# Cross-attention and quantized FFN on one core: the loads of the opening in another order, and the weight preparation 8 to 16 steps later

### Which function is being tuned?

```python
def reference(x, ctx, gamma, w_gate, w_up, w_down, ln_weight):
    q, kv = layernorm(x), ctx
    qk = einsum('bhdq,bhdl->bhql', q, kv) / sqrt(8)        # 16 batches x 8 heads, 256 x 256
    x = x + gamma * einsum('bhql,bhdl->bhdq', softmax(qk), kv)
    a = layernorm(x)
    h = silu(bit_linear(a, w_gate)) * bit_linear(a, w_up)  # 256 -> 1024
    return x + bit_linear(rms_norm(h, ln_weight), w_down)  # 1024 -> 256
# bit_linear: activations rounded to 8 bits by their row's maximum,
# weights rounded to -1, 0, 1 by the mean of their absolute values
```

### Which lines change?

Tile 0's stacks were loaded in two halves of the heads with a semaphore of their own; they are now loaded whole by the functions of the other tiles. ScalarE issues, ahead of the steps, tile 1's splitting and k stores, the k loads of tiles 0 and 1, w_gate behind tile 1's k stores (it was behind tile 0's first), and w_up behind tile 1's k loads. SyncE issues the q stores and q loads of tiles 0 and 1 there. The clearing of tile 0's `q_stack` moves from VectorE to GpSimd. Steps of the weight preparation move later, as the constants show (w_gate, w_up, w_down in this order).

```diff
-ACT_W, ACT_LATE, ACT_W_DOWN = -4, 29, 32
+ACT_LATE, ACT_W_DOWN = 29, 32
-ACT_WS, PE_W, DVE_W, POOL_WQ, DVE_WQ = (-8, 22, 44), (3, 26, 46), (3, 26, 46), (22, 28, 54), (25, 34, 58)
-WB = {28: 0, 32: 1, 36: 2, 40: 3, 60: 4, 62: 5}
+ACT_WS, PE_W, DVE_W, POOL_WQ, DVE_WQ = (8, 34, 52), (12, 37, 54), (12, 37, 54), (22, 38, 55), (25, 42, 60)
+WB = {28: 0, 32: 1, 44: 2, 48: 3, 62: 4, 66: 5}
...
 # sync
-            for c in range(PARTS):
-                sp.wait_ge((s_p1, s_p2, s_p3)[c], 2)
-                store(sp, 0, 1, c)
-            sp.wait_ge(s_qst[0], PARTS * DMA)
-            sp.wait_ge(s_clear, 2)
-            load_first(sp, 1, 0)
-            load_first(sp, 1, 1)
+            for t in range(2):
+                for c in range(PARTS):
+                    sp.wait_ge((s_p1, s_p2, s_p3)[c], 2 * t + 2)
+                    store(sp, t, 1, c)
+                if t == 0:
+                    load_q(sp, 0)
             sp.wait_ge(s_rows, 1)
             load_ones(sp, 0)
+            load_q(sp, 1)
+            load_ones(sp, 1)
...
 # tensor
-                    if n == 0:
-                        pe.wait_ge(s_first, 2 * PARTS * DMA)
-                    elif i == (0 if t else HALF):
+                    if i == 0:
                         pe.wait_ge(s_stack[t % NBUF], 2 * PARTS * DMA * (t // NBUF + 1))
...
 # scalar
             store(act, 0, 0, 0)
-            load_w(act, 0)
...
             act.activation(q_parts[:, 0, 1, :], rest[:, 1, :], ACT.Copy).then_inc(s_p2, 1)
-            act.wait_ge(s_p3, 2)
-            for c in range(PARTS):
-                act.wait_ge(s_kst[c][0], DMA)
-            act.wait_ge(s_clear, 1)
-            load_first(act, 0, 0)
-            load_first(act, 0, 1)
+            act.wait_ge(s_c[1], DMA)
+            act.activation(k_parts[:, 1, 0, :], c_sb[:, 1, :], ACT.Copy).then_inc(s_p1, 1)
+            act.wait_ge(s_p1, 3)
+            store(act, 1, 0, 0)
+            load_k(act, 0)
+            act.wait_ge(s_xhat, 2)
+            act.activation(q_parts[:, 1, 0, :], xhat[:, 1, :], ACT.Copy).then_inc(s_p1, 1)
+            act.wait_ge(s_r1, 3)
+            act.activation(k_parts[:, 1, 1, :], rest[:, 0, :], ACT.Copy).then_inc(s_p2, 1)
+            act.wait_ge(s_p2, 3)
+            store(act, 1, 0, 1)
+            act.wait_ge(s_r1, 4)
+            act.activation(q_parts[:, 1, 1, :], rest[:, 1, :], ACT.Copy).then_inc(s_p2, 1)
+            act.wait_ge(s_p3, 3)
+            store(act, 1, 0, 2)
+            load_w(act, 0)
+            load_k(act, 1)
+            load_w(act, 1)
...
-                if m == ACT_W:
-                    act.wait_ge(s_first, 2 * PARTS * DMA)
-                    act.wait_ge(s_stack[0], 2 * PARTS * DMA)
-                    load_w(act, 1)
...
 # vector
             third_part(dve, 0, 1)
-            dve.memset(q_stack[:, 0].rearrange("p b l -> p (b l)").bitcast(F32), 0.0).then_inc(s_clear, 1)
...
                 if m == 2 * FIRST:
+                    dve.wait_ge(s_clear, 2)
                     clear_rows(dve, 1)
                     clear_rows(dve, 2)
...
 # gpsimd
             pool.tensor_tensor(rstd[:, 0:1], rstd[:, 0:1], neg_half[:, 0:1], ALU.pow).then_inc(s_rstd, 1)
+            pool.memset(q_stack[:, 0].rearrange("p b l -> p (b l)").bitcast(F32), 0.0).then_inc(s_clear, 1)
```

More of the change, by code:

```diff
@@ L216, in build @@
         s_stack = [sem(f"stack_loaded{i}") for i in range(NBUF)]
-        s_first = sem("first_heads_loaded")
         s_a = sem("a_scores")
@@ L331, in load_k @@
         def load_k(eng, t):
-            if 0 < t < NBUF:
+            if t < NBUF:
                 eng.wait_ge(s_clear, 2 * (t + 1))
@@ L341, in load_q @@
         def load_q(eng, t):
+            if t < NBUF:
+                eng.wait_ge(s_clear, 2 * (t + 1))
             eng.wait_ge(s_qst[t % 2], PARTS * DMA * (t // 2 + 1))
@@ L347, in load_q @@
                               rows).then_inc(s_stack[t % NBUF], DMA)
-        def load_first(eng, k, half):
-            heads = slice(half * HALF, (half + 1) * HALF)
-            done = (s_first, s_stack[0])[half]
-            for c in range(PARTS):
[L354 to L361, removed]
         def load_w(eng, k):
@@ L396, in _ @@
                 t = tile_at(m, SP_STORE)
-                if t:
+                if t is not None and t >= 2:
                     for c in range(PARTS):
@@ L402, in _ @@
                 t = tile_at(m, SP_LOAD)
-                if t:
+                if t is not None and t >= 2:
                     if t >= NBUF:
                         sp.wait_ge(s_b, BH * (t - NBUF + 1))
-                    if t == 1:
-                        sp.wait_ge(s_stack[0], 2 * PARTS * DMA)
                     load_k(sp, t)
@@ L630, in _ @@
                 t = tile_at(m, ACT_QK1)
[L631 to L634, removed]
+                if t is not None and t >= 2:
+                    act.wait_ge(s_kst[0][t % 2], DMA * (t // 2))
+                    act.wait_ge(s_qst[t % 2], PARTS * DMA * (t // 2))
                     act.wait_ge(s_c[min(t, EARLY)], DMA)
@@ L639, in _ @@
                 t = tile_at(m, ACT_QK2)
-                if t:
-                    if t >= 2:
-                        act.wait_ge(s_kst[1][t % 2], DMA * (t // 2))
+                if t is not None and t >= 2:
+                    act.wait_ge(s_kst[1][t % 2], DMA * (t // 2))
                     for k in range(2):
```

### Where does the old version spend its time?

One profiled execution on the slowest core, in us unless ns is written; L12 is line 12 of the kernel. 1 busy time (PEld: TensorE's weight loads), 2 busy tenths in 40 slices (PEclk: granted clock), 3 DMA queues, 4 the chain that ended last, 5 costly groups with the idle time before them and its releaser, 6 DMA issues.

```text
span 210.6 us, 4307 instructions
## 1 busy us (share of the span) xinstructions
PE 156.8 (74%) x1374; PEld 90.5 (43%) x1382; DVE 158.3 (75%) x288; ACT 134.6 (64%) x270; POOL 114.8 (55%) x290
## 2 busy tenths in 40 slices
PE   0003846929799698998989898899989977953864
PEld 0002335615455345654555464556446534422322
DVE  5778974574869599879978997998898893364381
ACT  4106255755677786788688778869777786862331
POOL 4038367028313678658676865875386266276140
PEclk9999975885999999999999999999999999997595
DMA  5935863975213430522243052315000000000000
GB/s 153 268 108 173 247 218 89 387 216 159 52 28 96 134 77 2 185 73 74 68 162 80 28 166 79 89 38 191 27 1 5 29 2 7 25 0 3 25 0 25
DMA packets 15707, 19.95 MB, mean 95 GB/s; under 512 B 2597, under 2 KB 14005, under 8 KB 14677
## 3 DMA queue, kind: packets, MB, share of 16 engines
q1 hardware_dynamic: 11397, 14.43, 22.9%
q10 hardware_dynamic: 4288, 5.24, 7.8%
HBM read 15.20 MB, written 4.19 MB: 92 GB/s over the span
## 4 chain that ended last, share of the span: by engine, by line
PE 27%; POOL 26%; DMA 12%; issue 12%; DVE 9%; ACT 6%; SPq 5%; ACTq 1%; POOLq 1%; DVEq 0%
PE psO L480 6%; POOL hw L323 5%; PE psB L464 5%; DMA w_sb<-in_L_ffn_w_down_dram 5%; PE psA L450 5%; POOL hq L1034 4%; DMA q_stack<-mt 3%; PE psG L586 3%; DVE h L869 3%; PE psG L549 3%; DVE gu L858 2%; ACT th L690 2%; SPq L360 2%; DMA k_scratch<-k_parts 2%; POOL hrms L1017 2%
## 5 line engine op out<-in xcount | busy, mean ns | idle before, releaser
L779 DVE TENSOR_REDUCE mneg<-psA 128x2 f32<-128x512 f32 x128 | 82.3, 679 | 12.4 <-PE psA L450 11.9
L620 ACT ACTIVATE probs<-psB 128x512 f32<-128x512 f32 x128 | 73.1, 596 | 18.4 <-PE psB L464 17.8
L450 PE MATMUL psA<-k_stack,q_stack 120*128 120x256 bf16 x256 | 52.4, 294 | 17.4 <-DMA q_stack<-q_scratch 17.4
L464 PE MATMUL psB<-q_stack,k_stack 128*128 128x256 bf16 x256 | 50.2, 281 | 5.3 <-DMA q_stack<-mt 3.4
L450 PEld LDWEIGHTS psA<-k_stack,q_stack 120*128 120x128 bf16 x256 | 22.8, 104 | 31.9 <-issue 24.7
L480 PE MATMUL psO<-probs,vt 128*32 128x256 f32 x512 | 35.1, 393 | 1.0 <-ACT probs L620 1.0
L464 PEld LDWEIGHTS psB<-q_stack,k_stack 128*128 128x128 bf16 x256 | 22.9, 101 | 18.0 <-ACT probs L620 5.8
L323 POOL TENSOR_TENSOR hw<-h,lnw 128x512 f32<-128x512 f32 x15 | 19.2, 1280 | 19.7 <-DVE h L869 12.0
L480 PEld LDWEIGHTS psO<-probs,vt 128*32 128x32 f32 x512 | 13.5, 110 | 13.8 <-issue 6.8
L858 DVE SCALAR_TENSOR_TENSOR gu<-th,psG 128x512 f32<-128x512 f32 x15 | 10.3, 688 | 9.2 <-ACT th L690 9.2
L690 ACT ACTIVATE th<-psG,tscale 128x512 f32<-128x512 f32 x15 | 10.3, 689 | 6.6 <-PE psG L549 6.6
(11 more groups left out here) (138 smaller groups left out, 257.5 us busy)
## 6 DMA issues: line engine op xcount, KB each, us to landing
k_stack<-k_scratch SPq DMA_DIRECT2D x21, 192.0 KB
q_stack<-q_scratch SPq DMA_DIRECT2D x21, 192.0 KB
q_scratch<-q_parts SPq DMA_DIRECT2D x24, 64.0 KB, 2.2
k_scratch<-k_parts SPq DMA_DIRECT2D x21, 64.0 KB, 2.1
w_sb<-in_L_ffn_w_gate_dram ACTq DMA_DIRECT2D x1, 1024.0 KB, 6.4
w_sb<-in_L_ffn_w_up_dram ACTq DMA_DIRECT2D x1, 1024.0 KB, 6.3
w_sb<-in_L_ffn_w_down_dram ACTq DMA_DIRECT2D x1, 1024.0 KB, 9.7
out_dram<-y_sb SPq DMA_DIRECT2D x8, 128.0 KB, 1.8
```

What stands on the lines that cost most here:

```text
L450: mm = pe.matmul(psA[n % A_BANKS][:, qt * L:(qt + 1) * L], q_stack[0:A_ROWS, t % NBUF, bh, qt * P:(qt + 1) * P], k_stack[0:A_ROWS, t % NBU ...
L464: mm = pe.matmul(psB[b % 2][:, lt * L:(lt + 1) * L], k_stack[:, t % NBUF, bh, lt * P:(lt + 1) * P], q_stack[:, t % NBUF, bh, :], start=Tru ...
L620: act.activation(probs[:, b % RING, :], psB[b % 2][:, :], ACT.Exp, scale=SCALE).then_inc(s_exp, 1)
L779: dve.tensor_reduce(mneg[:, k % MBUF, QT * (bh % HALF):QT * (bh % HALF + 1)], psA[n % A_BANKS][:, :].rearrange("p (q l) -> p q l", q=QT), ...
```

### How fast was the old version?

| what | value |
|---|---|
| time, median of 3 | 212.44 us (212.18 to 213.44) |
| profiled execution: time, span | 212.44 us, 210.6 us |
| busy share: PE, DVE, ACT, POOL | 74%, 75%, 64%, 55% |
| first A matmul, first B matmul, first tile's sums copied out | 17.37 us, 33.52 us, 60.24 us |
| 79.1 to 97.8 us, one tile period in steady state | 18.70 us, PE busy 17.11, DVE 16.54, ACT 15.06, POOL 13.35 |
| loads of w_gate, w_up, w_down: issue to landing | 6.4, 6.3, 9.7 us |
| granted TensorE clock: 17.4 to 34.2, 34.2 to 47.3, 47.3 to 60.3, 60.3 to 179 us | 0.84, 0.76, 0.80, 1.00 |

### What happened to the run time?

Run time went up by 2.5%.

The changed kernel takes 218.05 us (median of 4, 216.3 to 220.28) where the kernel before takes 212.31 beside it: a ratio of 1.0251, 95% interval 1.0135 to 1.0368. Ratios leave out executions over 1.5% above the fastest of the same kernel, which the medians and ranges contain. The traced execution took 217.3 us, with a span of 215.5 (before: 210.6).

What follows compares the result with a forecast made beforehand. A steady tile's 18.70 us holds 17.11 us of TensorE, untouched, so only earlier first tiles count: 1.7 us by the first B matmul plus net 1.5 to 2 us in the B stretch, about 3.6 us, giving 208.8 us (205.0 to 212.4).

Steps and rivals of the forecast that it cites:

- The wait of 2.15 us for w_down goes, and with it the stretch of the first exponentials gets 1.5 to 2 us shorter.: B stretch: w_down, summed 8 steps later, no longer makes its sum wait 2.15 us; net gain there 1.5 to 2 us.
- The higher granted clock that I had counted in: B stretch: less crowding from later transfers, with a higher granted clock, gains another 1.5 us or so.
- w_up's sum among the exponentials costs 2.1 us.: B stretch: w_up's sum now stands between exponentials, a cost of 2.1 us set against the gains there.
- The change touches nothing behind the first tile's sums, so what is won by then reaches the end.: Steady state untouched: what is won by the copy of the first tile's sums (60.24 us) should reach the end.
- The first B matmul comes 1.7 us earlier.: Ahead of the first B matmul: it comes at about 31.8 instead of 33.52 us, a gain of 1.7 us.
- the slower way that I had priced at 215 us: w_gate lands at 25 us, first B slips 2 to 3 us, w_up's sum adds 2.1; slower by over 1%: chance 0.11.
- VectorE's maxima can start at 17.1 us.: Opening: VectorE loses 1.76 us of clearing and 0.38 us of issue, so first row maxima start near 17.1, not 19.2 us.

### Why was the prediction wrong?

The kernel became slower by 2.5%, where I had forecast a gain of 3.6 us (1.7%), with 11% for slower.

**The main cause is the new steps of the weight preparation; they are enough for the loss without the new order of the loads.** With the loads and the clearing of the kernel before and only these steps changed, the kernel took 217.69 us, a ratio of 1.0282 to before; the whole change took 218.05 us, 1.0251. The largest single piece in the traces is a collision at step 48 of the steps that all engines walk: VectorE's statistics of tiles 3 to 7 come late (46.78 instead of 43.49 us, half of which is the later first exponential), ScalarE waits 2.45 us for the rows that depend on them, and w_up's last transposes, moved to this very step, wait for a bank that ScalarE empties behind that wait. TensorE idles 3.35 us. With nothing but the statistics moved four steps earlier, those 3.35 us became 0.79, and the ratio fell from 1.0251 to 1.0140, with intervals that still overlap. With w_gate's mean moved behind the first eight units as well, it fell to 1.0089 (1.0051 to 1.0127), clear of the changed kernel's 1.0135 to 1.0368.

Point by point:

- *The wait of 2.15 us for w_down goes, and with it the stretch of the first exponentials gets 1.5 to 2 us shorter.* This step failed. The wait went, as forecast, but the stretch got 2.22 us longer. The higher granted clock that I had counted in came too (0.88 against 0.78), but TensorE was busy there about as long as before and idle for 8.2 instead of 5.6 us. I had counted a wait on one engine as time to be had, without asking what else ran during it: the statistics and the rows normalised from them took from 43.5 to 48.5 us, and the stop at w_down's sum (ScalarE from 42.99, where its wait began, to 47.17 us) had covered most of that. With w_down's steps alone moved, ScalarE indeed waits 1.76 us for these rows instead, and TensorE idles no less in this stretch (6.7 against 5.6 us).
- *w_up's sum among the exponentials costs 2.1 us.* The price of the sum was right (1.91 us and 0.20 us of reading), but its other work was left out of the sum: rounding, limiting and transposes now stand there too. With w_up's steps alone moved the stretch grew by only 1.14 us, and the time by 0.5%, and TensorE waited 0.16 us ahead of w_up's last transposes instead of 3.35. The product of w_up's and w_down's ratios alone is 1.004, against 1.0282 for all new steps: the collision at step 48 stands only in traces with both moved.
- *The change touches nothing behind the first tile's sums, so what is won by then reaches the end.* This step failed by 1.52 us. I had read w_down's two last transposes at steps 62 and 66 as too late to matter. They stand between the first tile's sums and their normalisation: 1.02 us of ScalarE, which TensorE waits out for 1.31 us, and 0.69 us of VectorE. In each of the four traces with these steps and a granted clock of 1.00 there, w_down's steps alone among them, the next sums came 20.0 us after the first instead of 18.5.
- *The first B matmul comes 1.7 us earlier.* It came 1.2 us later (34.72 against 33.52 us). The path was named rightly, w_gate's landing, sum and mean between the seventh and eighth unit, and so was its issue (14 to 15 us forecast, 14.68 measured); mis-sized was the landing. I had taken 6.4 us from before, and it took 8.5: in that stretch the DMA engines were 93% busy at 285 GB/s, with tile 0's q stacks, tile 1's stores and k stacks beside it. They had been 90% busy at 262 GB/s beside the landing of 6.4 us, so of what was moved w_gate's 1024 KB got a smaller share, by these numbers some 123 of 285 GB/s against 164 of 262. The Trainium skill (DMA: Bandwidth & Descriptors, section "Queues, rings and completion order") says that a DMA engine takes turns, packet by packet, between the queues that have work for it; w_up's 12.6 us beside both queues' stacks, 6.3 before, is in line with that, and no row here shows the turns themselves. With the mean moved behind the first eight units, the first exponential came 2.54 us earlier in the trace, and the time fell by about 1.0 us, which the intervals do not resolve. So the slower way that I had priced at 215 us had the right place, but it was the smaller part. The 1.7 us themselves were read from one trace: with w_down's steps alone moved, which leaves everything up to here as before, the first B matmul came at 31.66 us without any wait for the maxima's rows.
- *VectorE's maxima can start at 17.1 us.* They started at 19.16, as before (19.21), though VectorE had been relieved of 1.76 us of clearing: tile 0's stacks were loaded at 18.54, not at 15 to 17 us. The first unit now waits for them whole, where half of the heads was enough before (17.37 us). VectorE itself was done with its clearings only at 18.29 us: one of its first instructions had been held up by 1.45 us (last section), and its last part of q followed 1.09 us later than before (8.36 against 7.27 us).

What stays open: in the traced executions with the old loads and the new steps, and with the statistics moved alone, the second tile took about 1.5 us longer than in the changed kernel (21.5 against 20.0 us), with w_up's steps alone 1.6 us longer than before (20.10 against 18.49), each at a mean granted clock of 0.92 instead of 1.00. Why some executions lose the clock there was not tried. Traced executions lie up to 3.2 us off their kernel's median (209.7 against 212.87 us with w_down's steps alone), so differences of stages do not add up to those of the medians. The new loads were not run with the old steps, and w_gate's steps were not moved alone on the old loads, so the share of either is not separated; with all new steps on the old loads the first exponential was not later than before.

### What carries over to other kernels?

Before a wait is booked as a gain, list what the other engines do while it lasts and which of that is needed next; if that chain is longer than the work which stays, the wait only changes its name, and moving the chain's own start earlier is what shortened the wait here (TensorE's 3.35 us became 0.79). Work that is moved "later" in a kernel whose engines run fixed orders must be checked at its new place for three things: the bank it shares, the queue it stands in, and the dependent chain it splits. A landing time read in one stretch holds only beside the same traffic.

### Hardware behaviour that I had not expected

Moving the clearing of `q_stack` to GpSimd slowed VectorE. In the changed kernel:

```profile
4.95 1.80 POOL L917 MEMSET q_stack<- 128x2048 f32 x1
5.04 1.86 DVE L740 TENSOR_SCALAR xhat<-x_sb,mv,rstd 128x256 f32<-128x256 f32 x1 [0.74 <-POOL rstd L916]
```

and before, with GpSimd idle:

```profile
5.06 0.41 DVE L751 TENSOR_SCALAR xhat<-x_sb,mv,rstd 128x256 f32<-128x256 f32 x1 [0.74 <-POOL rstd L927]
```

The same instruction took 1.86 us instead of 0.41, ending 0.15 us after GpSimd's clearing, and q's first part followed 1.09 us later (6.93 against 5.84 us). The Trainium skill (SBUF — State Buffer, section "Who interferes with whom") says that VectorE and GpSimd share a port pair as an exclusive lock, which `tensor_scalar` can take in its two-port modes, and that the one who comes second is blocked for the other's whole instruction; the two rows agree with that. The first maxima start at 19.16 us in the changed kernel and 19.21 before; when they would have started without this delay, no run shows.
